# A third block of row partners from stage 19, a lower slack for gathers and six last sums on VectorE, in a recommender's pair-interaction kernel

## What was changed

In the second half, stage 19 gets a third row block: its pairs with fields 16 to 23 become four row units (one for each tile) instead of four units summed by TensorE. The fields 16 to 23 of tiles 4 to 7 are gathered into the slots of `emb` that tiles 2 and 3 used, behind the last product of the second pass, and no longer into the ring `staged`. The last six row units are summed by VectorE instead of three, and the slack below which GpSimd takes a gather ahead of a halving goes from 9000 to 6000 (ns of the estimate). The shares of sums get an entry of their own for stages from 10 on in the last pass, with the same numbers.

```diff
--- before.py
+++ after.py
@@ -25,22 +25,24 @@
 X_STACKS = 16
 FIELD_TILES = 6
 GROUP = 32
-BLOCKS_FROM = ((4, 14), (4, 8))
+BLOCKS_FROM = ((4, 14), (4, 8, 19))
 FEW = 2
 RUN = 7
 
 UNITS_AHEAD = 2
 X_AHEAD = 5
 LOADS_AHEAD = 3
-LAST_BY_VECTOR = 3
+LATE_STAGE = 10
+LAST_BY_VECTOR = 6
 LAST_ROWS_BY = 0.4
 LAG = 10
 MLP_PACE = 0.6
-GATHER_SLACK = 9000
+GATHER_SLACK = 6000
 PACE = 1.1
 
 QUOTA = ({"scalar": 0.86, "gpsimd": 0.00, "vector": 0.14},
          {"scalar": 0.72, "gpsimd": 0.28, "vector": 0.00},
+         {"scalar": 0.70, "gpsimd": 0.30, "vector": 0.00},
          {"scalar": 0.70, "gpsimd": 0.30, "vector": 0.00})
 BACKLOG = {"scalar": 22937, "gpsimd": 6112, "vector": 9662}
 HALVE_TWICE = 0.4
@@ -165,7 +167,7 @@
         self.loaded = [s for s, (_, k) in enumerate(self.stages) if width_of(k, D)]
         self.load_at, self.load_after = self.rings([width_of(self.stages[s][1], D) for s in self.loaded],
                                                         W_COLUMNS, 2)
-        self.staged = [s for s, (_, k) in enumerate(self.stages) if 2 * k >= 16]
+        self.staged = [s for s, (_, k) in enumerate(self.stages) if 2 * k >= self.kept(self.stages[s][0])]
         self.staged_at, self.staged_after = self.rings([self.tiles_of(self.stages[s][0]) for s in self.staged],
                                                        STAGED_TILES, 1)
         self.groups = []
@@ -235,6 +237,17 @@
         p, k = self.stages[self.loaded[n]]
         return k - LOADS_AHEAD if p == 0 and k > LOADS_AHEAD else None
 
+    def kept(self, p):
+
+
+        layout = self.layout(p)
+        return layout.width * len(layout.blocks_from)
+
+    def third_ends(self):
+
+
+        return self.of_stage[(len(PASSES) - 1) * (self.F // 2) - 1][-1]
+
     def half_of(self, p):
         return PASSES[p][0] // self.NB
 
@@ -389,6 +402,8 @@
         def gather_ok():
             p, f, _ = gathers[0]
             s = p * (F // 2) + f // 2
+            if 16 <= f < self.kept(p):
+                return have(("product", self.third_ends()))
             if f < 16:
                 return self.field_ends(p) is None or have(("product", self.field_ends(p)))
             j = self.staged_after[self.staged.index(s)]
@@ -538,7 +553,7 @@
             unit = units[u]
             if unit.kind != "rows":
                 return "tensor"
-            quota = QUOTA[unit.p]
+            quota = QUOTA[unit.p + (unit.p == len(PASSES) - 1 and unit.k >= LATE_STAGE)]
             queued = {"scalar": busy["scalar"] - now + work["scalar"],
                       "gpsimd": max(busy["gpsimd"] - now, 0) + work["gpsimd"],
                       "vector": sum(finish_cost(f) for f in finishes if units[f].how == "vector")}
@@ -747,10 +762,19 @@
 
             return tile % FIELD_TILES
 
+        def block_of(p, b, tile):
+
+
+            if b < FIELDS // 8:
+                return emb[:, field_of(tile), b * BANK:(b + 1) * BANK]
+            t = tile - PASSES[p][0]
+            return emb[:, field_of(PASSES[1][0]) + t // 2, t % 2 * BANK:(t % 2 + 1) * BANK]
+
         def gathered_into(p, k, tile):
 
-            if 2 * k < FIELDS:
-                return emb[:, field_of(tile), 2 * k * D:2 * (k + 1) * D]
+            if 2 * k < plan.kept(p):
+                b, at = divmod(2 * k * D, BANK)
+                return block_of(p, b, tile)[:, at:at + 2 * D]
             return staged[:, plan.staged_at[plan.staged.index(p * (F // 2) + k)] + tile - PASSES[p][0], :]
 
         def xt_of(p, k0, k1):
@@ -819,7 +843,10 @@
                     if f == 0 and n == 1 and t == PASSES[1][0]:
                         pool.wait_ge(idx_rest_loaded, 16)
                     if f % 2 == 0 and t == PASSES[n][0]:
-                        if f >= FIELDS:
+                        if FIELDS <= f < plan.kept(n):
+                            if f == FIELDS:
+                                pool.wait_ge(prod_ready, plan.third_ends() + 1)
+                        elif f >= FIELDS:
                             j = plan.staged_after[plan.staged.index(s)]
                             if j is not None:
                                 pool.wait_ge(x_transposed, plan.group_of[plan.staged[j]] + 1)
@@ -914,7 +941,7 @@
                     if unit.kind == "rows":
                         u_in = acc("unit", n)[:, :, :]
                         v = product_of(n).rearrange("p (g c) -> p g c", g=2)
-                        e = emb[:, field_of(unit.tile), unit.b * BANK:(unit.b + 1) * BANK]
+                        e = block_of(p, unit.b, unit.tile)
                         e = e.unsqueeze(1).broadcast_to([P, 2, BANK])
                     elif unit.kind == "own":
                         u_in = acc("unit", n)[:, :, 0:wide]
```

## The program it belongs to

```python
# 40 tables, batch 1024, D = 64; W: (780, 64, 64), one matrix for each pair of fields
e = jnp.stack([tbl_0[ids[:, 0]], ..., tbl_39[ids[:, 39]]], axis=1)      # (1024, 40, 64)
i_idx, j_idx = np.triu_indices(40, k=1)
viW = jnp.einsum('bpd,pde->bpe', e[:, i_idx, :], W)
z = jnp.einsum('bpe,bpe->bp', viW, e[:, j_idx, :])                      # (1024, 780)
h = jnp.concatenate([z, dense_ctx], axis=1)                             # (1024, 796)
h = jnp.maximum(h @ W_top1 + b_top1, 0.0)                               # 512
h = jnp.maximum(h @ W_top2 + b_top2, 0.0)                               # 256
y = h @ W_top3                                                          # (1024, 1)
```

## The kernel as it stood

| | before |
|---|---|
| time, median of three | 616.11 us (615.77 to 617.57) |
| profiled execution, its own time / span | 618.68 us / 616.7 us |
| TensorE matmul busy | 588.9 us (95%) |
| VectorE busy | 500.0 us (81%) |
| ScalarE busy | 556.0 us (90%) |
| GpSimd busy | 414.1 us (67%) |
| mean granted TensorE clock | 0.992 |
| chain of waits by engine | PE 77%, POOL 16%, issue 3%, DMA 2% |

### Profiler output for the unedited kernel

One profiled execution on the slowest core, in us unless ns is written; L12 is line 12 of the kernel. 1 busy time (PEld: TensorE's weight loads), 2 busy tenths in 40 slices (PEclk: granted clock), 3 DMA queues, 4 the chain that ended last, 5 costly groups with the idle time before them and its releaser, 6 DMA issues.

```text
span 616.7 us, 13794 instructions
## 1 busy us (share of the span) xinstructions
PE 588.9 (95%) x3748; PEld 288.6 (47%) x3748; DVE 500.0 (81%) x498; ACT 556.0 (90%) x4386; POOL 414.1 (67%) x434
## 2 busy tenths in 40 slices
PE   0779999999999999999999999998999999999998
PEld 0335555565556655655346434533343333333346
DVE  0368989999999899999884789986899999997721
ACT  1079999999999999999989999997899999999953
POOL 6777777777787788878787799886788861221000
PEclk9989999999999999999999999998999999999999
DMA  3342444338542444431522101225023302200000
GB/s 73 99 133 70 130 148 153 115 109 273 181 117 72 136 154 120 143 117 34 177 59 68 24 12 61 68 74 198 13 83 89 95 15 79 86 2 2 1 1 1
DMA packets 22719, 55.24 MB, mean 90 GB/s; under 512 B 7761, under 2 KB 9169, under 8 KB 20722
## 3 DMA queue, kind: packets, MB, share of 16 engines
q1 hardware_dynamic: 12402, 43.86, 21.4%
q0 software_dynamic: 10240, 10.51, 8.5%
HBM read 54.33 MB, written 0.00 MB: 88 GB/s over the span
## 4 chain that ended last, share of the span: by engine, by line
PE 77%; POOL 16%; issue 3%; DMA 2%; DVE 0%; ACT 0%; DVEq 0%; ACTq 0%
PE uacc L1034 25%; PE uacc L1024 23%; PE zacc L1047 15%; POOL prod L840 6%; POOL staged L829 6%; PE side L1072 4%; POOL emb L829 4%; PE side L1006 3%; PE uacc L1028 3%; PE uacc L1072 1%; PE uacc L1077 1%; DMA staged<-in_tbl,idx 1%; PE side L1077 1%; PE side L1063 1%; DMA emb<-in_tbl,idx 0%
## 5 line engine op out<-in xcount | busy, mean ns | idle before, releaser
L860 ACT ACTIVATE prod<-prod 128x64 f32<-128x64 f32 x2144 | 512.5, 248 | 2.6 <-DVE prod L929 2.6
L860 ACT ACTIVATION_READ_ACCUMULATOR prod<-prod 128x1 f32 x2144 | 418.0, 195 | 0.0
L929 DVE TENSOR_TENSOR prod<-uacc,xt 128x1024 f32<-128x1024 f32 (+1 forms) x220 | 243.1, 1120 | 49.4 <-PE uacc L1034 45.7
L929 DVE TENSOR_TENSOR prod<-uacc,emb 128x1024 f32<-128x1024 f32 x200 | 240.4, 1217 | 29.7 <-PE uacc L1024 28.7
L829 POOL DMA_INDIRECT staged<-in_tbl,idx x192 | 181.8, 947 | 52.8 <-issue 48.3
L1024 PE MATMUL uacc<-w_sb,xt 64*128 64x512 f32 x800 | 208.2, 610 | 1.3 <-ACT xt L851 0.9
L1034 PE MATMUL uacc<-xt,w_sb 64*128 64x256 f32 (+1 forms) x1128 | 193.0, 456 | 1.5 <-ACT xt L851 1.4
L829 POOL DMA_INDIRECT emb<-in_tbl,idx x128 | 121.1, 946 | 39.9 <-issue 36.3
L840 POOL TENSOR_TENSOR prod<-prod 128x512 f32<-128x512 f32 (+1 forms) x110 | 111.0, 1011 | 54.5 <-DVE prod L929 49.5
L1034 PEld LDWEIGHTS uacc<-xt,w_sb 64*128 64x128 f32 x1128 | 103.6, 189 | 80.5 <-issue 47.4
L1047 PE MATMUL zacc<-prod,pick 128*32 128x256 f32 (+1 forms) x1248 | 113.9, 447 | 1.8 <-DVE prod L929 1.8
(11 more groups left out here) (34 smaller groups left out, 92.7 us busy)
## 6 DMA issues: line engine op xcount, KB each, us to landing
w_sb<-in_weights SPq DMA_DIRECT2D x6, 1152.0 KB, 5.5
w_sb<-in_weights SPq DMA_DIRECT2D x6, 1024.0 KB, 4.9
w_sb<-in_weights SPq DMA_DIRECT2D x6, 896.0 KB, 5.0
w_sb<-in_weights SPq DMA_DIRECT2D x6, 768.0 KB, 4.3
w_sb<-in_weights SPq DMA_DIRECT2D x6, 640.0 KB, 4.1
w_sb<-in_weights SPq DMA_DIRECT2D x3, 1280.0 KB, 5.4
w_sb<-in_w SPq DMA_DIRECT2D x2, 1792.0 KB, 10.0
w_sb<-in_weights SPq DMA_DIRECT2D x6, 512.0 KB, 7.4
```

Source lines behind the costliest of these rows:

```text
L860: last = act.activation(pv[:, j * D:(j + 1) * D], pv[:, j * D:(j + 1) * D], ACT.Copy, accum_out=zv[:, j:j + 1])
L929: dve.tensor_tensor(v, u_in, e, ALU.mult).then_inc(prod_ready, 1)
```

## Forecast, written ahead of the run

The prediction took TensorE to set the pace where the change acts. It took 2.1 us off for removed sums and added nothing, with a late gather staying: 616.1 - 2.1 = 614.0 us, range 607.5 to 619.5.

## Timing with the edit

About level: a run takes 0.49% less time than it did.

| | before | after |
|---|---|---|
| time, median, run side by side | 617.56 us | 614.29 us |
| ratio after / before | | 0.9951 (95%: 0.9941 to 0.9961), 3.0 us less |
| profiled execution, its own time / span | 618.68 / 616.7 us | 612.48 / 610.6 us |
| TensorE busy | 588.9 us | 583.9 us |
| VectorE / ScalarE / GpSimd busy | 500.0 / 556.0 / 414.1 us | 503.5 / 552.2 / 417.8 us |

The medians differ by 3.3 us; the ratio, by which the change is judged here, gives 3.0 us with an interval of 2.4 to 3.6. The profiled spans differ by 6.1 us, twice that. About half of the 6.1 us is not the change: it is the clock behind one late gather. These are windows of the kernel before and then of the changed one (PE, PEld, DVE, ACT, POOL busy, then granted clock, DMA share, GB/s), each with a line of TensorE's timeline behind them, and the changed kernel's with TensorE's wait ahead of them.

The account below looks back on a forecast made before the run.

Parts of the forecast that it names:

- What bounds the kernel there: Last stage: TensorE busy without a gap from 560 to 597 us; VectorE has work for 15.5 of 20 us from 560.
- The term of the sum: Last stage, TensorE: summing matmuls of four units, sixteen records in the chain, go; 2.1 us off.
- Nothing added for the new sums: Last stage: VectorE's idle time from 560 us holds three more units at 1.21 us each, 3.6 us; nothing on.
- The lower slack for gathers: GpSimd's single queue of gathers and halvings: the lower slack shifts its order towards halvings.
- its strongest case for a slower kernel: GpSimd's gathers: with 3 us less slack two stages wait for a gather; 5.7 us more make 619.7 us.
- The late gather stays: TensorE's 2.3 us wait for a gather: likeliest, one of about this size stays, at this or another stage.
- its cost: Late gather: 2.3 us wait, and granted clock 0.66 in the ten microseconds around, worth up to 3.4 us more.
- The new wait for the second pass's end: Gathers of fields from 16 on: costs nothing, first gathered at 306.46 us, behind that pass's last matmuls.

## Review

### Why the time came out as predicted, and which steps of the prediction were wrong

**The main cause.** The change took off 3.0 us by the ratio of 0.9951 (the medians are 614.29 and 617.56 us), since TensorE, which sets the pace in the last stage, has less summing to do there: twelve units' sums in four groups, 6.75 us, became eight units' in two groups, 3.71 us. The stretch from the multilayer part behind the last stage's first units to the second half's own layers fell by the same amount, from 37.98 to 34.95 us, at full clock in both kernels.

**The absolute time was close partly by luck.** 614.0 us were forecast and 614.29 measured. The forecast started from 616.1 us, but side by side with the changed kernel the kernel before took 617.56 us. A start 1.5 us too low and a saving too small (2.1 us, against 3.0 by the ratio and 3.3 by the medians) nearly cancelled.

**What bounds the kernel there: right.** The prediction said that TensorE works without a gap there and that VectorE has time for new sums. With the six last sums by VectorE and no third block, the kernel stayed where it was (1.000, 0.9986 to 1.0014), so unloading ScalarE by itself was worth nothing.

**The term of the sum was mis-sized: 2.1 us forecast, 3.0 measured.** The prediction took the 2.07 us of one group of four units as the whole effect. The step that failed is that the other groups would stay as they were. They did not: the new order of the list scheduler also joined three groups of five, one and two units (2.70, 0.98 and 1.00 us) into one of six units, 2.71 us, behind the last units, with the other two units gone to the first group. Sums cost by pairs of units, since a unit fills two of four column groups: one unit took 0.98 us and two took 1.00, five 2.70 and six 2.71. And 0.2 of the 2.07 us was no summing: the group waited for its last product, where others of four units took 1.85 us. With nothing removed and the last eight sums put into one group, the kernel before gained 1.1 us in the stretch (37.98 to 36.88 us, ratio 0.998, 0.9963 to 0.9996). With the old groups put back, the changed kernel lost 1.3 us (34.95 to 36.28 us). "TensorE: Matmul & The Clock Gate" of the Trainium skill says in Part 3, on packing small matmuls, that matmuls in different parts of the array run at the same time; the trace agrees, with four column groups in the time of two (1.00 against 0.98 us).

**Removed work was not time gained by itself.** The 2.07 us group, left out of the kernel before with no other step moved, gave back only 0.89 us: VectorE waited 1.2 us for a product slot that ScalarE held, TensorE's next sums waited for a product behind it (0.7 us lost), and TensorE's units ran at VectorE's pace where the sums had stood (0.5 us). With that group left out and the other sums in one group as well, with a multilayer part moved ahead, 2.68 us went, more than the 0.89 and 1.10 us of the two alone. So that the forecast of 2.1 us came as near as it did was partly luck: the removal alone was worth less than forecast, and the regrouping, which the forecast did not have, made up for it.

**Nothing added for the new sums: right, with one condition.** VectorE's three more sums of 1.21 us found room; GpSimd summed two row units more and ScalarE one fewer. The prediction did not see that VectorE's three were needed, though ScalarE was busy for all of the 20 us from 560 us in the kernel before: with the third block and only three last sums by VectorE, ScalarE's sums ended at 594.2 us and held TensorE for 1.6 us, and the ratio was 0.9975 (0.9960 to 0.9991) instead of 0.9951.

**The lower slack for gathers: wrong.** The prediction said that it shifts GpSimd's order towards halvings, and its strongest case for a slower kernel rested on that (two late gathers, 619.7 us). The scheduler gives the same lists on all engines with a slack of 9000 and of 6000, and the lists of the two kernels are the same up to the last stage. The one late gather stayed: 2.3 us in both, ending at 426.87 and 426.88 us.

**The late gather stays: right; its cost: not fixed.** The wait came out the same. The loss of clock behind it did not: 0.64 and 0.68 granted between 425 and 435 us in the one execution, 1.00 in the other, 3.1 us apart (the prediction had taken up to 3.4). It is chance between executions, not an effect of the change, since the programs do not differ there. In the profiled executions of the six variants, whose lists agree up to the last stage as well, the wait was 2.1 to 2.6 us; four kept 1.00 in these ten microseconds, one had 0.82 and 0.84, and one 0.66 and 1.00.

**The new wait for the second pass's end: right.** No wait of GpSimd for a product at a gather shows in the changed kernel.

### What to carry to other kernels

Count small column-tiled matmuls by the steps that they fill, not by number: an odd one cost a full step here (0.86 us), so collecting sums until they come in pairs, behind the last unit, gained 1.1 us without removing work. Before taking a removed matmul off the time, ask who else must have arrived by then (the next product, a buffer that another engine holds); give that engine filler to hide behind. And see first whether a changed parameter of a scheduler alters the order at all.

### What the runs showed of the hardware

By the chain of waits a unit right behind a group of sums took 1.06 us, the next one 0.86, so each change from summing in 32 columns to multiplying in 64 rows cost 0.20 us. A unit right behind a multilayer part took 1.06 us as well. "TensorEngine Tiling (Array Packing)" of the Trainium skill says under Key Properties that changing the tiling mode drains TensorE; the 0.20 us agree with that, though no run here shows the drain by itself. Unexpected was that the same wait of 2.3 us, behind the same instructions, let the clock fall to its lower level (1.2 of 2.4 GHz) in one execution and not in another. The granted clock from 427 to 430 us was 0.50 in the kernel before and 1.00 in the changed one:

```profile
427.00:430.00 3.00, 3.00 (x10) 1.64 (x12) 0.00 (x0) 2.01 (x14) 1.68 (x2) 0.50 0.57 201
```

```profile
427.00:430.00 3.00, 3.00 (x16) 1.45 (x17) 1.39 (x2) 2.46 (x18) 1.73 (x3) 1.00 0.54 207
```

Among the variants the clock held behind a wait of 2.5 us (the changed kernel with the old groups) and fell behind one of 2.1 us (the changed kernel with three last sums by VectorE), so the length of the wait alone did not decide it here.
